# Quantizing each tile in two column halves, and a matmul wait of its own for each of two PSUM buffers

## The edit

`emit_quant` works on two column halves of the same tile: the same twelve VectorE instructions and two squares now exist once for each half, on half the columns, and are emitted as front(0), front(1), mid(0), mid(1), back(0), back(1). VectorE waits for the squares of its own half by the count taken when they were emitted. The gate/up matmuls of a chunk wait for the last product of the same PSUM half (`sV_sg[g]`) instead of the last product of all.

```diff
@@ -123,43 +123,77 @@
         idnf = es.enter_context(nc.sbuf_tensor("idnf", [128, 128], F32))
 
         def emit_quant(src_ap, F, q, out_ap):
-            nb = F // 16
-            src3 = src_ap.rearrange("p (b k) -> p b k", k=16)
-            r, s = q["r"][:, 0:nb], q["s"][:, 0:nb]
-            xn, c1, c2, cc, mm_ = (q["xn"][:, 0:F], q["c1"][:, 0:F], q["c2"][:, 0:F],
-                                   q["cc"][:, 0:F], q["m"][:, 0:F])
+            F2 = F // 2
+            nb2 = F2 // 16
+            halves = []
+            for h in range(2):
+                c0 = h * F2
+                r = q["r"][:, h * nb2:(h + 1) * nb2]
+                s = q["s"][:, h * nb2:(h + 1) * nb2]
+                halves.append(dict(
+                    src3=src_ap[:, c0:c0 + F2].rearrange("p (b k) -> p b k", k=16),
+                    r=r, s=s,
+                    rb=r.unsqueeze(2).broadcast_to([128, nb2, 16]),
+                    sb=s.unsqueeze(2).broadcast_to([128, nb2, 16]),
+                    xn=q["xn"][:, c0:c0 + F2], c1=q["c1"][:, c0:c0 + F2],
+                    c2=q["c2"][:, c0:c0 + F2], cc=q["cc"][:, c0:c0 + F2],
+                    m=q["m"][:, c0:c0 + F2],
+                    xn3=q["xn"][:, c0:c0 + F2].rearrange("p (b k) -> p b k", k=16),
+                    c13=q["c1"][:, c0:c0 + F2].rearrange("p (b k) -> p b k", k=16),
+                    out3=out_ap[:, c0:c0 + F2].rearrange("p (b k) -> p b k", k=16)))
             C = lambda fn: p.chain("vector", fn, sV)
-            C(lambda e: e.tensor_reduce(
-                out=r, in_=src3, axis=AX.X, op=ALU.max, apply_absolute_value=True))
-            C(lambda e: e.tensor_scalar(
-                out=s, in0=r, scalar1=1.0 / 6.0, scalar2=1e-12, op0=ALU.mult, op1=ALU.max))
-            C(lambda e: e.reciprocal(out=r, in_=s))
-            rb = r.unsqueeze(2).broadcast_to([128, nb, 16])
-            sb = s.unsqueeze(2).broadcast_to([128, nb, 16])
-            xn3 = xn.rearrange("p (b k) -> p b k", k=16)
-            C(lambda e: e.tensor_tensor(out=xn3, in0=src3, in1=rb, op=ALU.mult))
-            C(lambda e: e.tensor_scalar(
-                out=c1, in0=xn, scalar1=M_HALF, scalar2=M_HALF, op0=ALU.add, op1=ALU.subtract))
-            C(lambda e: e.tensor_scalar(
-                out=c2, in0=xn, scalar1=M_ONE, scalar2=M_ONE, op0=ALU.add, op1=ALU.subtract))
-            p.wait("scalar", sV)
             A = lambda fn: p.chain("scalar", fn, sA)
-            A(lambda e: e.activation(out=cc, in_=c1, func=AF.Square))
-            p.wait("vector", sA)
-            C(lambda e: e.tensor_scalar(
-                out=mm_, in0=cc, scalar1=6.25, scalar2=None, op0=ALU.is_ge))
-            p.wait("scalar", sV)
-            A(lambda e: e.activation(out=cc, in_=c2, func=AF.Square))
-            C(lambda e: e.copy_predicated(out=c1, mask=mm_, data=c2))
-            p.wait("vector", sA)
-            C(lambda e: e.tensor_scalar(
-                out=mm_, in0=cc, scalar1=25.0, scalar2=None, op0=ALU.is_ge))
-            C(lambda e: e.tensor_scalar(
-                out=c2, in0=xn, scalar1=M_TWO, scalar2=M_TWO, op0=ALU.add, op1=ALU.subtract))
-            C(lambda e: e.copy_predicated(out=c1, mask=mm_, data=c2))
-            c13 = c1.rearrange("p (b k) -> p b k", k=16)
-            out3 = out_ap.rearrange("p (b k) -> p b k", k=16)
-            C(lambda e: e.tensor_tensor(out=out3, in0=c13, in1=sb, op=ALU.mult))
+            a_sq1, a_sq2 = {}, {}
+
+            def front(h):
+                d = halves[h]
+                C(lambda e, d=d: e.tensor_reduce(
+                    out=d["r"], in_=d["src3"], axis=AX.X, op=ALU.max,
+                    apply_absolute_value=True))
+                C(lambda e, d=d: e.tensor_scalar(
+                    out=d["s"], in0=d["r"], scalar1=1.0 / 6.0, scalar2=1e-12,
+                    op0=ALU.mult, op1=ALU.max))
+                C(lambda e, d=d: e.reciprocal(out=d["r"], in_=d["s"]))
+                C(lambda e, d=d: e.tensor_tensor(
+                    out=d["xn3"], in0=d["src3"], in1=d["rb"], op=ALU.mult))
+                C(lambda e, d=d: e.tensor_scalar(
+                    out=d["c1"], in0=d["xn"], scalar1=M_HALF, scalar2=M_HALF,
+                    op0=ALU.add, op1=ALU.subtract))
+                p.wait("scalar", sV)
+                A(lambda e, d=d: e.activation(out=d["cc"], in_=d["c1"], func=AF.Square))
+                a_sq1[h] = sA.n
+                C(lambda e, d=d: e.tensor_scalar(
+                    out=d["c2"], in0=d["xn"], scalar1=M_ONE, scalar2=M_ONE,
+                    op0=ALU.add, op1=ALU.subtract))
+
+            def mid(h):
+                d = halves[h]
+                p.wait("vector", sA, a_sq1[h])
+                C(lambda e, d=d: e.tensor_scalar(
+                    out=d["m"], in0=d["cc"], scalar1=6.25, scalar2=None, op0=ALU.is_ge))
+                p.wait("scalar", sV)
+                A(lambda e, d=d: e.activation(out=d["cc"], in_=d["c2"], func=AF.Square))
+                a_sq2[h] = sA.n
+                C(lambda e, d=d: e.copy_predicated(out=d["c1"], mask=d["m"], data=d["c2"]))
+
+            def back(h):
+                d = halves[h]
+                p.wait("vector", sA, a_sq2[h])
+                C(lambda e, d=d: e.tensor_scalar(
+                    out=d["m"], in0=d["cc"], scalar1=25.0, scalar2=None, op0=ALU.is_ge))
+                C(lambda e, d=d: e.tensor_scalar(
+                    out=d["c2"], in0=d["xn"], scalar1=M_TWO, scalar2=M_TWO,
+                    op0=ALU.add, op1=ALU.subtract))
+                C(lambda e, d=d: e.copy_predicated(out=d["c1"], mask=d["m"], data=d["c2"]))
+                C(lambda e, d=d: e.tensor_tensor(
+                    out=d["out3"], in0=d["c13"], in1=d["sb"], op=ALU.mult))
+
+            front(0)
+            front(1)
+            mid(0)
+            mid(1)
+            back(0)
+            back(1)
 
         QUEUES = ("scalar", "sync")
         QSEM = {"scalar": dA, "gpsimd": dG, "sync": dS, "vector": dV}
@@ -686,15 +720,14 @@
                     ic_chunks = [(0, 512), (512, 512), (1024, 512), (1536, 512),
                                  (2048, 512), (2560, 256)]
                     p.wait("tensor", sV, wT_done)
-                    sV_h = sV.n
-                    sV_sg = {0: 0, 1: 0}
+                    sV_sg = {0: sV.n, 1: sV.n}
                     hqTa2 = hqT.ap().rearrange("p (q x) -> p q x", q=2)
                     for tt in range(NTT + 1):
                         if tt < NTT:
                             hpar = tt % 2
                             for ci, (i0, ilen) in enumerate(ic_chunks):
                                 g = ci % 2
-                                p.wait("tensor", sV, sV_h)
+                                p.wait("tensor", sV, sV_sg[g])
                                 for i in range(NCT):
                                     p.do("tensor", lambda e, tt=tt, i=i, i0=i0, ilen=ilen, g=g:
                                          e.matmul(out=ps_g.ap()[:, g * 512:g * 512 + ilen],
```

## The program it belongs to

```python
def fp4_quant_dequant(x):                      # blocks of 16 along the last dim
    xb = x.reshape(shape[:-1] + (shape[-1] // BLOCK, BLOCK))
    scale = jnp.max(jnp.abs(xb), axis=-1, keepdims=True) / 6.0
    scale = jnp.maximum(scale, jnp.float32(1e-12))
    xn = xb / scale
    idx = jnp.searchsorted(_MID, jnp.abs(xn))  # grid 0 .5 1 1.5 2 3 4 6
    return (_GRID[idx] * jnp.sign(xn) * scale).reshape(shape)

def fp4_linear(x, w):
    return jnp.einsum('bsk,nk->bsn', fp4_quant_dequant(x), fp4_quant_dequant(w))

x = _layernorm(x + attention(x))               # D = 1024, 16 heads, T = 2048
gate = fp4_linear(x, w_gate)                   # 2816 x 1024
y = fp4_linear(x, w_up)                        # 2816 x 1024
h = jax.nn.silu(gate) * y
x = _layernorm(x + fp4_linear(h, w_down))      # 1024 x 2816
```

## The kernel as it stood

| | |
|---|---|
| time, two runs | 3569.95 and 3615.31 us, median 3592.63 us |
| profiled execution | 3570.4 us (span of its slowest core 3568.8 us, of the fastest 3545.3 us) |
| mean granted TensorE clock of the cores | 0.713 to 0.719 |
| VectorE (DVE) busy | 2091.6 us, 59% of the span |
| TensorE (PE) busy | 1442.7 us, 40% |
| ScalarE (ACT) busy | 952.8 us, 27% |
| chain that ended last | DVE 45%, PE 25%, ACT 15%, issue 8%, DMA 5% |
| `ps_g` matmuls L700 | 194.0 us busy, 497.4 us idle before them, 496.8 of it released by the product L719 |
| mask L149, all 54 calls | 75.9 us busy, 136.5 us idle before it, all released by the square L147 |

### Profiler output for the unedited kernel

One profiled execution on the slowest core, in us unless ns is written; L12 is line 12 of the kernel. 1 busy time (PEld: TensorE's weight loads), 2 busy tenths in 40 slices (PEclk: granted clock), 3 DMA queues, 4 the chain that ended last, 5 costly groups with the idle time before them and its releaser, 6 DMA issues.

```text
span 3568.8 us, 23508 instructions; the slowest of 8 cores (3545.3 to 3568.8 us)
## 1 busy us (share of the span) xinstructions
PE 1442.7 (40%) x7186; PEld 536.5 (15%) x7186; DVE 2091.6 (59%) x2320; ACT 952.8 (27%) x736; POOL 22.5 (1%) x37
## 2 busy tenths in 40 slices
PE   5775566565656561100000100105334343342198
PEld 2331111111111120000000000002111121111143
DVE  2006777777777335778877777773554645546433
ACT  1225555555555332111111111111111111111022
POOL 0000000000000000000000000000000000000000
PEclk9997888888888775555555555558777687777589
DMA  4110000000000232111211111100000010100254
GB/s 71 24 24 0 1 1 1 1 1 1 1 1 1 53 118 77 37 52 60 79 60 36 42 41 35 47 24 0 22 28 24 26 32 20 29 23 26 81 178 157
DMA packets 88459, 136.83 MB, mean 38 GB/s; under 512 B 59154, under 2 KB 59154, under 8 KB 87314
## 3 DMA queue, kind: packets, MB, share of 16 engines
q1 hardware_dynamic: 73986, 88.66, 8.1%
q0 software_dynamic: 9744, 29.89, 3.6%
q10 hardware_dynamic: 4608, 16.78, 1.2%
HBM read 102.25 MB, written 34.08 MB: 38 GB/s over the span
## 4 chain that ended last, share of the span: by engine, by line
DVE 45%; PE 25%; ACT 15%; issue 8%; DMA 5%; SPq 1%; DVEq 1%; ACTq 0%; POOL 0%; POOLq 0%
DVE SDr L415 9%; ACT PT L427 8%; PE ps_g L700 5%; PE ps_o L806 4%; DVE qc L153 4%; DVE qc L159 4%; DVE qxn L140 4%; DVE qr L132 4%; PE ps_u L706 4%; ACT qcc L147 3%; PE ps_q L293 3%; DVE qc L141 2%; DVE qc L143 2%; DVE qm L149 2%; DVE qc L157 2%
## 5 line engine op out<-in xcount | busy, mean ns | idle before, releaser
L415 DVE TENSOR_TENSOR SDr<-ps_s,Wd 128x512 f32<-128x512 f32 x1024 | 639.7, 683 | 311.8 <-PE ps_s L389 221.6
L427 ACT ACTIVATE PT<-SDr 128x2048 bf16<-128x2048 f32 x256 | 474.9, 1902 | 402.2 <-DVE SDr L415 402.2
L700 PE MATMUL ps_g<-wgT,x1qT 128*128 128x512 bf16 (+1 forms) x768 | 194.0, 401 | 497.4 <-DVE hbuf L719 496.8
L147 ACT ACTIVATE qcc<-qc 128x2048 bf16<-128x2048 bf16 (+1 forms) x54 | 118.5, 2194 | 1021.9 <-DVE qc L143 1021.9
L181 PE MATMUL ps_tp<-idn,wqo 128*128 128x128 bf16 x352 | 52.0, 291 | 774.7 <-DVE wqo L162 752.9
L363 PE MATMUL ps_av<-PT,VV 128*64 128x512 bf16 x1024 | 236.0, 453 | 222.3 <-DVE QT L450 222.3
L719 DVE TENSOR_TENSOR hbuf<-sg,ps_u 128x512 f32<-128x512 f32 x96 | 61.7, 643 | 384.4 <-ACT sg L713 384.4
L389 PE MATMUL ps_s<-QT,KT 64*128 64x512 bf16 x1024 | 222.2, 422 | 156.7 <-DVE SDr L415 151.8
L370 PE MATMUL ps_d<-PT,ones 128*64 128x512 bf16 x1024 | 226.8, 434 | 0.0
L713 ACT ACTIVATE sg<-ps_g 128x512 f32<-128x512 f32 x96 | 53.6, 559 | 522.2 <-PE ps_u L706 522.1
L706 PE MATMUL ps_u<-wuT,x1qT 128*128 128x512 bf16 (+1 forms) x768 | 177.1, 376 | 0.0
(11 more groups left out here) (95 smaller groups left out, 1800.5 us busy)
## 6 DMA issues: line engine op xcount, KB each, us to landing
wst<-wd SPq DMA_DIRECT2D x8, 1408.0 KB
wst<-wg SPq DMA_DIRECT2D x11, 1024.0 KB
wst<-wu SPq DMA_DIRECT2D x11, 1024.0 KB
hqT_scr<-hqT POOLq DMA_DIRECT2D x16, 704.0 KB, 3.4
hin<-hqT_scr SPq DMA_DIRECT2D x16, 704.0 KB
xres<-x SPq DMA_DIRECT2D x16, 512.0 KB, 4.2
x_scr<-ra ACTq DMA_DIRECT2D x16, 512.0 KB, 2.7
x1sl<-x_scr SPq DMA_DIRECT2D x8, 1024.0 KB
```

The source lines that it names most:

```text
L147: A(lambda e: e.activation(out=cc, in_=c1, func=AF.Square))
L415: return e.tensor_tensor(out=SDr.ap()[:, s8 * 512:(s8 + 1) * 512], in0=ps.ap()[:, b2 * 512:b2 * 512 + QC], in1=wd_ap, op=ALU.mult)
L427: e.activation(out=PT.ap()[:, 4 * g * QC:(4 * g + 4) * QC], in_=SDr.ap()[:, r8 * 2048:(r8 + 1) * 2048], func=AF.Exp), sA, 1)
L700: e.matmul(out=ps_g.ap()[:, g * 512:g * 512 + ilen], lhsT=x1qTa[:, i, tt * 128:(tt + 1) * 128], rhs=wgTa[:, i, i0:i0 + ilen], start=(i == ...
```

## On the chip

The edit saved 3.6% of the run time.

The changed kernel took 3435.14 us (median of 11 runs), against 3570.84 us before (median of 10): 135.7 us less. The ratio is 0.9635, with a 95% interval of 0.9588 to 0.9682; the two medians alone would give 0.962.

A forecast was written before the change was run, and what follows sets the result against it. VectorE was taken to set the pace in both the quantizations and the gate/up stage. 3570 us - 165 (gate/up) + 40 (longer quantizations) gave about 3445; the prediction was 3447 us, range 3415 to 3490.

The forecast's parts named there:

- the halves would cost time: Quantization: twelve added instructions a call cost 3.15 us against 2.1 or 2.8 removed, +40 us over the kernel.
- hidden wait: Quantization: VectorE's pause for the first square, 2.9 us at 2816 columns and 2.2 at 2048, which the halves should hide.
- two chunks, not one, would be ready when the quantization ends: Gate/up stage: with a wait for each PSUM half, TensorE computes two chunks while VectorE quantizes; part of the -165 us.
- the other chunks would follow back to back: Gate/up stage: chunks after the slow-starting one take 3.5 us each, against 5.3 before; part of the -165 us.
- The size of the gate/up saving: Gate/up stage: about 10.4 us saved in each of 14 tiles and 10 in each of the first two, -165 us.
- slow-starting chunk: Gate/up tile after a quantization: the chunk that starts at a low clock, counted at 5.9 us of some 17.
- The first two tiles: Gate/up stage: a saving of 10 us in each of these two tiles, within the -165 us.
- The way to a slower kernel: Gate/up chunks at the low clock throughout, 7.1 us each: the 27 us stay, about 3610 us; chance of slower 0.02.

## Review

### Why the prediction was right

**The cause of the outcome.** The gain comes from the gate/up matmuls. Those of a column chunk no longer wait for the last product of all (VectorE's multiplication that empties a chunk from PSUM) but for that of their own PSUM half. With this one wait changed and the quantization left at full width, the kernel took 3397.0 us against 3570.0, a ratio of 0.954, and its gate/up stage 665.9 us against 844.0. The other part of the change, the two halves, makes the kernel slower: alone it took 3617.3 us, a ratio of 1.014. Together they gave 3435.1 us; I had predicted 3447, within 3415 to 3490 (the terms themselves add up to 3445).

**That the halves would cost time: right.** From two widths of one instruction (2293 ns at 2048 columns, 3092 at 2816) I had worked out 0.16 us fixed and a gap of 0.10 us before each, 3.15 us for the twelve that a call gains (12 x 0.26 is 3.12), against a hidden wait of 2.1 or 2.8 us, and so +40 us over 54 calls. The x1 and weight stages became 9.6 and 25.3 us longer, where the terms gave 8 and 25, and a quantization of 2816 columns went from 29.0 to 29.4 us. With the halves alone the whole kernel lost 47 us. With four quarters in place of two halves each further instruction cost 0.265 us.

The Trainium skill, page "VectorE: DVE Perf Modes", section "The TRN2 errata — SBUF-src ops pay a fixed extra latency per instruction", gives a float32 tensor_tensor addition of N columns as (N + 151) / 0.96 ns, by which 2048 columns take 2291 ns and 512 take 691. The traces agree for the multiplication here: 2293 ns at 2048, and 693 ns at 512. The section advises tiles of 512 elements or more to spread the fixed cost. Quarters in place of halves had 512 and 704 columns and still cost 343 us over the halves, for VectorE, whose work was cut up, sets the pace of a quantization.

**That two chunks, not one, would be ready when the quantization ends: right.** Before, one product was ready there; now two run one after the other (1.28 us of busy time in all). With the quantization at full width and the own wait given to the first two chunks of a tile alone, the kernel took 3491.3 us against 3570.0, and 79 of the 178 us that the gate/up stage can save came back.

**That the other chunks would follow back to back: right.** Chunks that stood 5.30 us apart, with 1.69 us of idle TensorE in each, stand 3.45 us apart. That is the other 99 us of the stage. TensorE now sets the pace between two quantizations: VectorE stands idle for 2.8 us before each of these products. The Trainium skill, page "Perfetto Trace Analysis", section "Optimizing Tensor Performance", says that independent matmul groups should rotate through PSUM banks so that the evacuation of one overlaps the matmuls of the next. The trace agrees, with one condition that this kernel shows: the two halves of PSUM were there before, and chunks still stood 5.30 us apart until the wait told the halves apart.

**The size of the gate/up saving: 13 us too small.** I had put the gate/up saving at 165 us before the cost of the halves; with the wait alone the stage saved 178.1 on the slowest cores, 176 by the medians of the eight. A tile between two quantizations went from 27.3 us (56.3 us per tile less 29.0) to 16.2 (45.6 less 29.4), where I had counted 27.2 and 16.8. My slow-starting chunk of 5.9 us was too long: from its first matmul to that of the next chunk it took 5.4 us in the mean of the 14 tiles (4.7 to 6.2). The first two tiles, which have no quantization between them, saved 22.5 us together, not 20. This term is also the whole miss: the forecast took 125 us off in all, and the spans of the two profiled cores differ by 136.9. In the changed kernel the gate/up stage lost 172.3 us, where my terms gave 159 (165 less 6 for longer quantizations), and all the rest became 35 us longer, where they gave 34.

**The way to a slower kernel did not come.** I had said that at a low clock throughout, with chunks of 7.1 us, nothing would be saved. The mean granted clock of the stage went only from 0.77 to 0.74, and after the slow start 8 matmuls took 1.89 us, as before.

**The rival that fell.** VectorE's idle time before the mask, in which it waits for the first square of a quantization (136.5 us in all), was nearly equal to the gain (135.7 us) and vanished with the change. Reading the one as the cause of the other would have been wrong: with the halves alone that idle time vanished too, and the kernel was slower. Time that an engine no longer waits is no gain where the instructions that fill it were not there before.

### What to carry to other kernels

Look at what a double buffer's wait is counted against: if it is the last event of all, not the last of the same buffer, the second buffer gives no overlap between neighbouring groups, and the trace can show it as a constant idle time between them (here 1.69 us in 5.30). Before cutting a serial chain of VectorE instructions in two to hide a wait, multiply the added instructions by their fixed cost (0.26 us here, some 3.1 us a call) and compare with the wait (2.1 to 2.8 us). When two edits come together, run each alone: here one of them was worth -173 us and the other cost 47.

### What was not expected of the hardware

Doing a second chunk ahead did not spare the slow start. TensorE stood idle for 24.3 us in place of 26.1, and the first 8 matmuls then still took 3.57 us at a granted clock of 0.50, its lower level of 1.2 GHz, where warm ones take 1.89 us at 1.00. From the first matmul of that chunk to that of the next it took 7.5 us in the mean of 14 tiles before, 2.2 above the 5.30 of a warm chunk, and 5.4 us after, 2.0 above the 3.45. The slow stretch had no fixed length: in 7 of the 14 tiles before, every other one, the 8 up matmuls behind the gate matmuls took some 3.0 us as well, and in 5 of the 14 after.

The slowest core can mislead about the rest. With the halves alone, TensorE was busy 355.5 us in the gate/up stage of the slowest core, against 348.7 before, as if the longer quantizations had cost it clock. On six of the eight cores it was not so (349.0 us on one of them, at a mean granted clock of 0.78): the other two, neighbours, had a granted clock of 0.81 and 2.26 us for 8 warm matmuls in their last two tiles only. What set that off is not shown.
